# Attention outputs stored unscaled with the reciprocals of their softmax sums, and multiplied in the last stage on GpSimd

## What was changed

The output of a group is no longer multiplied by its reciprocals in the loop. The sum of its two halves is stored as it is, and the 512 reciprocals of the group are stored beside it in a new DRAM tensor. The diagonal matrices on GpSimd, the broadcast product on TensorE and the multiplying on VectorE are gone. In the last stage each block also loads its reciprocals, spread over 64 partitions a head, and GpSimd multiplies the block by them in place before ScalarE rounds it. The closing of the last group, the waits on `o_scaled` and the sizes of tiles follow from this.

```diff
@@ -120,6 +120,7 @@
         k_dram = nc.dram_tensor("k_scratch", [NIT, 2, D, S], F32).ap()
         v_dram = nc.dram_tensor("v_scratch", [NIT, S, D], F32).ap()
         o_dram = nc.dram_tensor("o_scratch", [NIT, D, S], F32).ap()
+        inv_dram = nc.dram_tensor("inv_scratch", [NIT, S], F32).ap()
 
         ident = sb("ident", [128, 128])
 
...
@@ -155,9 +156,8 @@
             acc_d = sb("acc_d", [128, 2, GQ], F32, two)
             acc_p = sb("acc_p", [128, 2, GQ], F32, two)
             acc = sb("acc", [128, GQ], F32, two)
-            diag = sb("diag", [128, GT, 128], F32, two)
             ident_r = sb("ident_r", [128, 128], F32R, two)
-            ones = sb("ones", [128, D], F32, two)
+            ones = sb("ones", [128, 1], F32, two)
             row_t = sb("row_t", [128, UR], F32, two)
             col_t = sb("col_t", [128, NCB, NCB, CB], F32, two)
             rrow_t = sb("rrow_t", [128, WR], F32, two)
...
@@ -238,16 +239,16 @@
         acc_ready = sem("acc_ready")
         sums_ready = sem("sums_ready")
         inv_ready = sem("inv_ready")
-        diag_ready = sem("diag_ready")
-        bc_ready = sem("bc_ready")
+        inv_stored = sem("inv_stored")
         o_ready = sem("o_ready")
         half_ready = sem("half_ready")
         o_summed = sem("o_summed")
-        o_scaled = sem("o_scaled")
         o_stored = sem("o_stored")
 
         wo_loaded = sem("wo_loaded")
         o_loaded = [sem("o_loaded0"), sem("o_loaded1")]
+        inv_loaded = [sem("inv_loaded0"), sem("inv_loaded1")]
+        o_normed = sem("o_normed")
         x_in_loaded = [sem("x_in_loaded0"), sem("x_in_loaded1")]
         wo_hi_done = sem("wo_hi_done")
         wo_lo_done = sem("wo_lo_done")
...
@@ -404,6 +405,14 @@
             copy_k_hi(0, 0)
             for c in range(NCB):
                 load_v(0, c)
+
+            def store_o(it, g):
+                G = it * NG + g
+                sp.wait_ge(o_summed, G + 1)
+                sp.dma_start(o_dram[it, :, g * GQ:(g + 1) * GQ], o_out[:]).then_inc(o_stored, 16)
+                sp.wait_ge(inv_ready, G + 1)
+                sp.dma_start(inv_dram[it, g * GQ:(g + 1) * GQ].rearrange("(t p) -> p t", p=128),
+                             inv_t[:], allow_slow_non_contiguous=True).then_inc(inv_stored, 16)
 
             def head(it, first, last):
                 for g in range(NG):
...
@@ -429,9 +438,7 @@
                             sp.wait_ge(unit_filled, NU * (G + 2) - NCB + c + 1)
                             load_k(k_mov, k_mov_in, it + 1, c)
                     if not (first and g == 0):
-                        sp.wait_ge(o_scaled, G)
-                        pit, pg = before(it, g)
-                        sp.dma_start(o_dram[pit, :, pg * GQ:(pg + 1) * GQ], o_out[:]).then_inc(o_stored, 16)
+                        store_o(*before(it, g))
                     if g == NG - 1 and not last:
                         for c in range(NCB):
 
...
@@ -450,6 +456,11 @@
                     sp.dma_start(o_in[:, b, c, :],
                                  o_dram[b * HEADS + 2 * c:b * HEADS + 2 * c + 2, :, bass.ds(i * TT, TT)]
                                  .rearrange("h d n -> (h d) n")).then_inc(o_loaded[b], 16)
+                for hh in range(2):
+                    heads = inv_dram[b * HEADS:(b + 1) * HEADS, bass.ds(i * TT, TT)].rearrange(
+                        "(c hh) n -> hh c n", hh=2)[hh]
+                    sp.dma_start(inv_in[hh * D:(hh + 1) * D, b], heads.unsqueeze(0).to_broadcast([D, CT, TT])
+                                 ).then_inc(inv_loaded[b], 16)
 
             def load_x(i, b):
                 sp.dma_start(x_in[:, b], xT[b, :, bass.ds(i * TT, TT)].rearrange("(c p) n -> p c n", p=128)
...
@@ -605,12 +617,6 @@
                                           start=True, stop=True)
                 mm.then_inc(sums_ready, 1)
 
-            def broadcast(it, g):
-
-                pe.wait_ge(diag_ready, it * NG + g + 1)
-                nc.tensor.matmul(ps_x[0:D, :], ones[:], diag.rearrange("p t n -> p (t n)"),
-                                 start=True, stop=True).then_inc(bc_ready, 1)
-
 
             for u in range(NU):
                 wait(pe, unit_maxed, u - NSLOT + 1)
...
@@ -625,7 +631,7 @@
                     for s in range(NP):
                         if s == NP - 1 and has_units:
                             if not (first and g == 0):
-                                pe.wait_ge(o_scaled, it * NG + g)
+                                pe.wait_ge(inv_ready, it * NG + g)
                             else:
                                 pe.wait_ge(max_row_set, 1)
                             max_rows(*after(it, g))
...
@@ -643,17 +649,14 @@
                         if not (first and g == 0):
                             if s == SUM_STEP:
                                 row_sums(*before(it, g))
-                            if s == BC_STEP:
-                                broadcast(*before(it, g))
 
             over_heads(pe, head)
             products(NIT - 1, NG - 1, NP - 1)
             row_sums(NIT - 1, NG - 1)
-            broadcast(NIT - 1, NG - 1)
-
 
             pe.wait_ge(wo_lo_done, 1)
-            pe.wait_ge(o_scaled, NIT * NG)
+            pe.wait_ge(o_summed, NIT * NG)
+            pe.wait_ge(inv_ready, NIT * NG)
             with pe.Fori(0, NTT) as i:
                 for b in range(B):
                     pe.wait_ge(o_lo_done, B * i + b + 1)
...
@@ -782,7 +785,7 @@
             nc.scalar.activation(wo_hi[:], wo_sb[:], ACT.Copy).then_inc(wo_hi_done, 1)
             with act.Fori(0, NTT) as i:
                 for b in range(B):
-                    act.wait_ge(o_loaded[b], 16 * CT * (i + 1))
+                    act.wait_ge(o_normed, B * i + b + 1)
 
                     act.wait_ge(out_proj, OPROJ0 + CT * (B * (i - 1) + b + 1))
                     nc.scalar.activation(o_hi[:, b], o_in[:, b], ACT.Copy).then_inc(o_hi_done, 1)
...
@@ -839,16 +840,6 @@
                     src = acc_p[:]
                 nc.gpsimd.tensor_tensor(acc_p[:], src, pT[:, s % PT], ALU.add).then_inc(pool_added, 1)
 
-            def diagonals(it, g):
-
-
-                pool.reg_add(group_reg, group_reg, 1)
-                pool.wait_ge(consts_loaded, 32)
-                pool.wait_ge(inv_ready, group_reg)
-                for t in range(GT):
-                    op = nc.gpsimd.tensor_scalar(diag[:, t, :], ident[:], inv_t[:, t:t + 1], None, ALU.mult)
-                op.then_inc(diag_ready, 1)
-
             for kb in range(NCB):
                 build_bias(0, 0, kb)
             subtract_columns(0)
...
@@ -884,7 +873,12 @@
 
             over_heads(pool, head)
             add_pair(NIT - 1, NG - 1, NP - 1)
-            diagonals(NIT - 1, NG - 1)
+
+            with pool.Fori(0, NTT) as i:
+                for b in range(B):
+                    pool.wait_ge(o_loaded[b], 16 * CT * (i + 1))
+                    pool.wait_ge(inv_loaded[b], 32 * (i + 1))
+                    nc.gpsimd.tensor_tensor(o_in[:, b], o_in[:, b], inv_in[:, b], ALU.mult).then_inc(o_normed, 1)
 
         @block.vector
         def _(dve):
...
@@ -1038,20 +1032,14 @@
 
             def inverse(it, g):
                 dve.wait_ge(sums_ready, it * NG + g + 1)
+                wait(dve, inv_stored, 16 * (it * NG + g))
                 nc.vector.reciprocal(inv_t[:], ps_x[:, 0:GT]).then_inc(inv_ready, 1)
 
             def add_half(it, g):
                 G = it * NG + g
                 dve.wait_ge(half_ready, G + 1)
-                nc.vector.tensor_tensor(o_sum[:], ps_o[0:D, :], o_sum[:], ALU.add).then_inc(o_summed, 1)
-
-            def output(it, g):
-
-                G = it * NG + g
-                dve.wait_ge(bc_ready, G + 1)
                 wait(dve, o_stored, 16 * G)
-                dve.wait_ge(o_summed, G + 1)
-                nc.vector.tensor_tensor(o_out[:], ps_x[0:D, :], o_sum[:], ALU.mult).then_inc(o_scaled, 1)
+                nc.vector.tensor_tensor(o_out[:], ps_o[0:D, :], o_sum[:], ALU.add).then_inc(o_summed, 1)
 
             for u in range(NU):
                 max_unit(0, 0, u)
```

More of the change, by code:

```diff
@@ L79 @@
 assert len(FILLS) % NSLOT == 0 and NU % NSLOT == 0
-HALF_STEP, ADD_STEP, MERGE_STEP, SUM_STEP, INV_STEP, DIAG_STEP, BC_STEP, OUT_STEP = 1, 1, 2, 3, 4, 5, 6, 7
+HALF_STEP, ADD_STEP, MERGE_STEP, SUM_STEP, INV_STEP = 1, 1, 2, 3, 4
 TABLE_STEPS = [3, 4, 5, 6, 7, 8]
@@ L177, in attention_kernel @@
             o_in = sb("o_in", [128, 2, CT, TT], F32, three)
+            inv_in = sb("inv_in", [128, 2, CT, TT], F32, three)
             x_in = sb("x_in", [128, 2, CT, TT], F32, three)
@@ L443, in _ @@
             over_heads(sp, head)
-            sp.wait_ge(o_scaled, NIT * NG)
-            sp.dma_start(o_dram[NIT - 1, :, (NG - 1) * GQ:], o_out[:]).then_inc(o_stored, 16)
+            store_o(NIT - 1, NG - 1)
             def load_o(i, b):
@@ L459, in _ @@
             sp.wait_ge(o_stored, 16 * NIT * NG)
+            sp.wait_ge(inv_stored, 16 * NIT * NG)
             for b in range(B):
@@ L737, in half @@
```

(9 more changed lines are left out.)

## What the kernel has to compute

```python
def _L0_conv_ref(x, w_qkv, w_out, rel_row_tab, rel_col_tab):    # b=2, h=64, w=48, d=512
    qkv = x.reshape(b, s, d) @ w_qkv                            # s = 3072
    q, k, v = ...                                               # 8 heads of 64
    attn = jnp.einsum('bhqd,bhkd->bhqk', q, k) * scale
    attn = attn + _rel_bias(rel_row_tab, rel_col_tab, h, w)[None]
    attn = jax.nn.softmax(attn, axis=-1)
    out = jnp.einsum('bhqk,bhkd->bhqd', attn, v)
    out = jnp.transpose(out, (0, 2, 1, 3)).reshape(b, s, d)
    return (out @ w_out).reshape(b, h, w, d)

x = x + _L0_conv_ref(_gn(x), w_qkv, w_out, rel_row_tab, rel_col_tab)   # _gn: group norm, 32 groups
```

## Baseline

| what | value |
|---|---|
| time, median of 3 runs | 3994.82 us (3993.27 to 3995.57) |
| profiled execution, span | 3992.8 us |
| first stage, until about | 460 us |
| last stage: outputs loaded from, first product, end | 3842.70, 3853.83, 3993 us |
| busy share of the span | PE 95%, DVE 75%, ACT 55%, POOL 56% |
| granted TensorE clock in the loop (560 to 3750 us) | 1.00 |
| the chain that ended last | PE 80%, issue 9%, DVE 9%, DMA 1% |

### One profiled run, no edit

How to read it: one execution, slowest core, us unless ns; L and a number is a source line. 1 busy time by engine, 2 the same in 40 slices (tenths; PEclk the granted TensorE clock), 3 DMA queues, 4 the chain that set the end, 5 groups by cost and what they waited for, 6 DMA issues and landing times.

```text
span 3992.8 us, 55345 instructions
## 1 busy us (share of the span) xinstructions
PE 3779.2 (95%) x17480; PEld 2177.4 (55%) x17480; DVE 2984.6 (75%) x4107; ACT 2183.2 (55%) x2180; POOL 2234.8 (56%) x1109
## 2 busy tenths in 40 slices
PE   5999699999999999999999999999999999999979
PEld 4888455555555555555555555555555555555557
DVE  6222478887878788888788888888787878788734
ACT  2222266665666556566666566666566666666521
POOL 0000356676766676667666666666666767676420
PEclk9999799999999999999999999999999999999989
DMA  6656623333332324242334243333333332333246
GB/s 224 166 161 163 165 46 83 86 80 91 77 85 69 90 63 107 64 105 58 91 67 104 65 104 66 89 68 89 74 78 91 80 90 68 84 74 93 61 143 248
DMA packets 221552, 390.12 MB, mean 98 GB/s; under 512 B 124640, under 2 KB 126944, under 8 KB 207968
## 3 DMA queue, kind: packets, MB, share of 16 engines
q1 hardware_dynamic: 221280, 386.54, 38.6%
HBM read 147.39 MB, written 88.08 MB: 59 GB/s over the span
## 4 chain that ended last, share of the span: by engine, by line
PE 80%; issue 9%; DVE 9%; DMA 1%; POOL 0%; ACT 0%; DVEq 0%; SPq 0%; POOLq 0%; ACTq 0%
PE ps L596 23%; PE ps L579 15%; PE ps L549 12%; PE ps L583 11%; PE ps L523 10%; DVE junk L1008 4%; PE ps L665 3%; PE ps L604 2%; DVE acc_d L1028 2%; PE ps L611 2%; DVE rows L987 2%; PE ps L558 1%; DMA v_stage<-in_w_qkv 1%; POOL bias L803 0%; DVE maxes L1008 0%
## 5 line engine op out<-in xcount | busy, mean ns | idle before, releaser
L733 ACT ACTIVATE pT<-ps 128x1024 f32<-128x1024 f32 x1152 | 1181.9, 1026 | 1154.8 <-PE ps L583 1149.4
L1008 DVE CUSTOM_DVE_ANT_0 junk<-ps,bias 128x1024 bf16<-128x1024 f32 x1152 | 1377.6, 1221 | 505.5 <-PE ps L549 500.8
L840 POOL TENSOR_TENSOR acc_p<-acc_p,pT 128x1024 f32<-128x1024 f32 x384 | 985.8, 2567 | 672.8 <-ACT pT L733 672.8
L579 PEld LDWEIGHTS ps<-q_rows,k_rows 127*128 127x128 f32 x4608 | 785.0, 190 | 867.9 <-issue 622.1
L596 PE MATMUL ps<-pT,v_sb 128*64 128x512 f32 x4608 | 1245.5, 619 | 0.6 <-DVE o_sum L1046 0.4
L579 PE MATMUL ps<-q_rows,k_rows 127*128 127x256 f32 x4608 | 1036.1, 306 | 34.6 <-issue 34.4
L583 PE MATMUL ps<-q_hi,k_st 128*128 128x512 f32 x2304 | 911.6, 396 | 0.0
L549 PE MATMUL ps<-k_mov,q_hi 128*128 128x512 f32 x2304 | 677.3, 399 | 52.0 <-DVE maxes L1008 39.8
L719 ACT ACTIVATE k_rows<-rows 64x1024 fp32r<-64x1024 f32 x576 | 608.1, 1056 | 30.5 <-DVE rows L987 16.4
L1028 DVE TENSOR_TENSOR acc_d<-acc_d,pT 128x1024 f32<-128x1024 f32 x384 | 589.5, 1535 | 39.4 <-ACT pT L733 34.3
L803 POOL TENSOR_TENSOR bias<-row_t,col_t 128x1920 bf16<-128x1920 f32 x144 | 539.4, 3747 | 4.7 <-DMA col_t<-in_col_win 4.3
(11 more groups left out here) (74 smaller groups left out, 2751.1 us busy)
## 6 DMA issues: line engine op xcount, KB each, us to landing
k_rows<-k_mov SPq DMA_DIRECT2D x192, 768.0 KB, 9.2
q_scratch<-qk_stage SPq DMA_DIRECT2D x96, 256.0 KB, 3.8
k_scratch<-qk_stage SPq DMA_DIRECT2D x96, 256.0 KB, 3.2
q_hi<-q_scratch SPq DMA_DIRECT2D x192, 128.0 KB, 8.3
k_mov<-k_scratch SPq DMA_DIRECT2D x48, 512.0 KB, 3.9
k_st<-k_scratch SPq DMA_DIRECT2D x48, 512.0 KB, 4.2
x_sb<-in_xT SPq DMA_DIRECT2D x8, 1536.0 KB, 11.3
v_scratch<-v_stage SPq DMA_DIRECT2D x48, 256.0 KB, 2.6
```

The costliest lines, as they stand in the source:

```text
L579: nc.tensor.matmul(bank[:, qb * n:(qb + 1) * n], k_rows[0:KB, g % 2, qb, j * 128:(j + 1) * 128], q_rows[0:KB, g % 2, qb * n:(qb + 1) * n], ...
L733: nc.scalar.activation(pT[:, s % PT], ps_slot[slot], ACT.Exp).then_inc(exp_done, 1)
L840: nc.gpsimd.tensor_tensor(acc_p[:], src, pT[:, s % PT], ALU.add).then_inc(pool_added, 1)
L1008: nc.vector.tensor_tensor_reduce(out=junk[:, c, :], in0=ps_slot[slot].rearrange("p a n -> p (a n)"), in1=bias[:, cb, c, row:row + KU], sca ...
```

## Timing with the edit

Change in run time: +0.55%.

The kernel after takes 4016.88 us, the median of 4 runs (4011.73 to 4021.49), against 3994.12 us before. The ratio is 1.0055, with a 95% interval of 1.0041 to 1.007: slower by about 22.8 us, where 63 us less had been forecast. The profiled execution of after spans 4009.9 us and is the fastest of its four; that of before spans 3992.8 us.

The account below looks back on a forecast made before the run. TensorE was taken to pace the attention loop, with VectorE having 556 us to spare. From 3994.8 us, minus 76 us for the loop and plus 13 us for the last stage gave 3932 us, range 3912 to 3956.

Parts of the forecast that it names:

- The last stage, the term of 13 us: Last stage: exposed first multiply and load, less a shorter closing chain, plus DMA overfill in six rounds; together plus 13 us.
- the exposed multiply: Last stage, first block: GpSimd's 128x2048 multiply, estimated at 5.1 us, is not hidden; those of later blocks mostly are.
- the start: Before the last stage's first product: about 8 us for exposed load and multiply, less some 4 us for a shorter closing chain.
- the rounds: Six rounds of the last stage: a third more traffic slightly overfills the DMA engines, 1 to 2 us each, 9 us.
- The strongest rival of the prediction: Last stage: load, multiply, rounding and product stop overlapping, 17 us a round, 101 us in all, about 4020 us; slower given 0.03.
- slower by over 0.2%: Whole kernel: the outcome that the change makes it slower by more than 0.2%, given a chance of 0.03.
- The loop, the term of 76 us: Attention loop: removing the broadcast product and VectorE's multiply from 96 query groups was counted as minus 76 us.
- TensorE's price of the product: Attention loop: the broadcast product costs 0.86 us of TensorE's time per group, 83 us over 96 groups.
- at least 0.68 us, 65 us in all, should still come out: Attention loop: where VectorE paces the next steps, its removed 0.68 us multiply still saves that much per group, 65 us.
- off the path: Attention loop: stores of sums and outputs are small and delay nothing, with a whole group of some 33 us to land in.

## Afterwards

### Why the prediction was wrong

The forecast was 3932 us: 76 us less in the loop, 13 us more in the last stage. Measured are 4016.88 us; in the profiled executions the loop lost 21.8 us and the last stage grew by 39.9 us. The main cause of the slower kernel is the last stage: with its loads of reciprocals and its multiply left out, the changed kernel took 3978.4 us, 38 us less than with them, and was 18 us faster than the kernel before. A stretch in which the granted clock is half is called a low stretch below; the groups of 512 queries of a head are numbered 0 to 5.

- **The last stage, the term of 13 us.** Its bytes were right (a third more), as was the exposed multiply (forecast 5.1 us for 128x2048, measured 4.6). Two sizes were wrong. The first was the start, from the last half sum to the first product, put at about 4 us net and measured at 13.9: there are 7.5 us more of loading in front of the first block and the multiply's 4.6, and the chain that closes the last group did not get shorter, since its last store of 512 reciprocals, one element of 4 bytes at a time, took 9.1 us to land (3812.38 us, 9.13 us in the chain). The second was the rounds, put at 1 to 2 us more each and measured, in the last four, at 28.2 us instead of 21.8. Even the forecast's own figures give more: a DMA share of 0.88 times four thirds is 1.17, and 1.17 rounds of 21.8 us are 3.8 us more than one.
- **Why a round grew: two limits of about the same size.** One is a chain of waits. The buffer of a block's loaded outputs is single, so the next load waits until the block is rounded, and the issuing engine keeps its program's order: the load follows the store of the last result, that follows VectorE's additions of x, and these stand behind the low part of the next block. So issue, load 11.2 us, multiply 4.6, rounding 1.9, low part and additions make a circle of 28.0 us. The other is the DMA rate: loads to 64 partitions made the 2 KB packets of the stage 110 ns instead of 92, 299 GB/s at full DMA engines (1.03), where the stage before reached 388 when they were full (3845 to 3860 us). Taking away either alone gained nothing: loads to 128 partitions gave 4020.96 us and rounds of 28.5 (the load came down from 11.2 to 8.4 us, but VectorE's low part, next to GpSimd's multiply, went from 2.29 to 5.65), and a second pair of buffers, for which the loops of the last stage are unrolled, 4035.33 us against 4026.1 with the unrolling alone. Both together gave rounds of 21.8 us and 4001.38 us. These three runs and their control show it. That the rate is one of partitions agrees with the Trainium skill, "SBUF — State Buffer", section "Door 1: The DMA port swizzle (why `[64,N]` ≈ `[32,N]`)", by which a transfer to partitions 0 to 63, or to 64 to 127, reaches only half of the ports. The runs show the lower rate (299 GB/s at full engines against 386 with the same bytes to 128 partitions), but not the ports.
- **The strongest rival of the prediction had half of the mechanism.** It said that load, multiply, rounding and product would no longer overlap, 17 us a round. Load, multiply and rounding do stand in one chain; the products do not, they still run beside it, and it was 6.4 us a round. Its 4020 us comes close to the measured 4016.88 us by luck: it had 101 us for the rounds where the whole stage grew by 39.9, and minus 76 us for the loop where 21.8 came out. I had given all of "slower by over 0.2%" 0.03. The chain could be read from the kernel before: its buffer of loaded outputs is filled again only when rounded, and 6.9 us of load, 1.9 and 2.3 us of rounding, 2.5 of additions and 5 of issue are already about 18.6 us of the 21.8. Another 4.6 us of multiply and 4.3 of load do not fit.
- **The loop, the term of 76 us.** TensorE's price of the product was right: with GpSimd's table work cut to an eighth in both kernels, all of groups 0 to 4 fell from 33.50 to 32.65 us. What failed is the step from it, "at least 0.68 us, 65 us in all, should still come out". It reckoned with two pacemakers, TensorE and a VectorE with 556 us to spare. The third is VectorE and GpSimd together. Where GpSimd builds two tables (steps 6 to 9 of groups 0, 2 and 3), they stop each other in turn, and the row of their instructions fixes when the maxima are ready. In groups 0 and 2 it ended no earlier: TensorE got the last maximum 28.94 and 29.45 us after the group's first mark (the copy of a half sum) in the kernel before, and 28.93 and 29.45 us in the kernel after, so the 0.85 us turned into a longer wait (1.53 us after 0.69, and 2.05 after 1.21). In group 3 the same wait grew too, but another of 0.67 us near its start was gone. Of the 14 middle heads only groups 1, 3 and 4 gave 0.9 us each. The multiply that left VectorE gave nothing there: with a dummy product of the broadcast's size put back on TensorE, and the multiply and the diagonals still gone, groups 0 to 4 had the lengths of before.
- **The clock took more.** With its product gone TensorE waits 2.04 us for the last maximum in group 2, where it waited 1.22, and the granted clock then fell from 1.00 to half (1.2 of 2.4 GHz) in 12 of 14 of these groups. A group with such a stretch takes 36.33 us instead of 34.77. In the loop there are 26 low stretches, 3 before; 18 of them stand in groups 0, 2 and 3 of the middle heads, at 1.56 us each 28 us. With the dummy product put back, groups 0 to 4 had none. The rows, TensorE in after and in before, with the wait in brackets:

```profile
2048.14 1.08 PE L608 MATMUL ps<-pT,v_sb 128*64 128x512 f32 x4
2051.27 0.66 PE L570 MATMUL ps<-ident_r,neg_max 128*128 128x128 f32 x4 [2.04 <-DVE neg_max L1008]
...
2053.28 1.98 PE L608 MATMUL ps<-pT,v_sb 128*64 128x512 f32 x4
```
```profile
2060.55 1.08 PE L596 MATMUL ps<-pT,v_sb 128*64 128x512 f32 x4
2062.85 0.66 PE L558 MATMUL ps<-ident_r,neg_max 128*128 128x128 f32 x4 [1.22 <-DVE neg_max L1014]
...
2064.43 1.08 PE L596 MATMUL ps<-pT,v_sb 128*64 128x512 f32 x4
```

  The four products after the wait take 1.98 us in place of 1.08.
- **The stores are not quite off the path, as I had put them.** The output is now written at step 1 of the next group instead of step 7, and its buffer is single. In the kernel after VectorE waited 9 times for the store before, 9.3 us in all; with the last stage unrolled it was 10 times and 24.9 us. This lies in group 5 (mean 35.59 us, 35.64 before), after the store that the issuing engine sends behind the loads of the next head's keys. It is read from traces and no run isolates it. The loop of the kernels with the unrolled last stage is 3286.5 to 3290.4 us, against 3270.8 to 3277.1 in the others; why unrolling a later stage lengthens group 5 stays open.

### What to carry to other kernels

Work that leaves a loop is worth its time only in those steps where its engine is the pacemaker: list the steps by what ends last in each, counting two engines that block each other as one more pacemaker, and expect nothing from the rest. Work that enters a single-buffered pipeline adds its whole latency to the circle of a round, so add up the circle (issue, landing, each engine, the in-order queues) and compare it with the round before asking how busy an engine is. If removing one suspected limit changes nothing, look for a second one of the same size before dropping the first.

### What the runs showed of the hardware

- Loads of 512 KB that spread rows over 64 partitions, a quarter of the bytes of their stage, made its average 2 KB packet 110 ns; the same bytes and repeated rows over 128 partitions, 91 ns.
- A store of 512 single elements of 4 bytes took 7.1 to 11.7 us to land, 8.7 in the median of 96 (the kernel whose last stage has no reciprocals); the last one, in front of the last stage, took 9.1 to 10.1 us over the traces. The store of 128 KB of outputs took 2.3 us before the change and 4.4 after it, in the median.
- A wait of TensorE of 2.04 us in an otherwise full loop was followed by half the clock in 12 of 14 places (10 and 12 of 14 in two other kernels with the same loop), one of 1.53 us in 6 of 28, one of 1.22 us in none of 14; each time the group was 1.56 us longer.
- An addition that takes 1.23 us alone on VectorE took up to 4.47 us beside GpSimd's table work; in the group read, in the kernels before and after, it ended 1.08 us after GpSimd's instruction.
